# Scores, values, stage: another order of TensorE's work inside each quad of a fused cross-attention and MLP kernel

**Profile.** One profiled execution on the slowest core, in us unless ns is written; L12 is line 12 of the kernel. 1 busy time (PEld: TensorE's weight loads), 2 busy tenths in 40 slices (PEclk: granted clock), 3 DMA queues, 4 the chain that ended last, 5 costly groups with the idle time before them and its releaser, 6 DMA issues.

```text
span 954.3 us, 20640 instructions
## 1 busy us (share of the span) xinstructions
PE 872.8 (91%) x7826; PEld 313.2 (33%) x7826; DVE 530.5 (56%) x1668; ACT 812.0 (85%) x884; POOL 183.4 (19%) x220
## 2 busy tenths in 40 slices
PE   6199999999999999999999999999999999999982
PEld 5033333333333333333333333333333333333221
DVE  6145564646556465655547465565756556464335
ACT  3079989998988999898899889899998989989980
POOL 0040211203121121302112031211213021220000
PEclk8589999999999999999999999999999999999995
DMA  4987472756547375764737465472657547464000
GB/s 107 164 136 122 88 118 68 128 83 108 110 86 117 73 120 85 111 113 79 118 73 122 79 110 112 83 119 73 117 88 108 112 80 116 85 108 56 2 17 6
DMA packets 99540, 90.65 MB, mean 95 GB/s; under 512 B 25587, under 2 KB 95828, under 8 KB 99412
## 3 DMA queue, kind: packets, MB, share of 16 engines
q1 hardware_dynamic: 81574, 84.73, 50.0%
q10 hardware_dynamic: 16320, 3.94, 3.4%
q0 software_dynamic: 1536, 0.54, 0.4%
HBM read 60.04 MB, written 25.18 MB: 89 GB/s over the span
## 4 chain that ended last, share of the span: by engine, by line
PE 63%; ACT 15%; DVE 10%; issue 4%; DVEq 4%; DMA 2%; ACTq 1%; SPq 0%; POOLq 0%; POOL 0%
PE acc L650 28%; PE scores L634 16%; ACT probs L503 14%; PE stage L547 6%; PE stage L556 5%; DVEq L865 2%; PE stage L663 2%; DVE k_span L859 1%; PE stage L572 1%; PE stage L678 1%; DVE gate_act L1051 1%; DVE reach L862 1%; PE stage L719 1%; ACT gate_tanh L508 1%; PE stage L579 1%
## 5 line engine op out<-in xcount | busy, mean ns | idle before, releaser
L503 ACT ACTIVATE probs<-scores 128x1024 f32<-128x1024 f32 (+1 forms) x832 | 788.3, 1040 | 102.7 <-PE scores L634 90.6
L650 PE MATMUL acc<-probs,v_ones 128*18 128x512 f32 (+1 forms) x3328 | 444.3, 602 | 0.6 <-issue 0.3
L634 PE MATMUL scores<-q_rows,k_rows 50*128 50x256 bf16 (+1 forms) x3328 | 266.2, 274 | 38.0 <-DMA q_rows<-s_scratch 16.9
L634 PEld LDWEIGHTS scores<-q_rows,k_rows 50*128 50x128 bf16 (+1 forms) x3328 | 125.1, 96 | 420.2 <-ACT probs L503 346.7
L650 PEld LDWEIGHTS acc<-probs,v_ones 128*18 128x18 f32 (+1 forms) x3328 | 58.8, 96 | 96.0 <-issue 49.2
L830 DVE TENSOR_SCALAR_CACHE_REDUCE k<-stage 128x512 f32<-128x512 f32 (+1 forms) x60 | 34.4, 573 | 100.2 <-PE stage L547 100.2
L432 POOL TENSOR_TENSOR rstd<-var_eps,minus_half 128x2 f32<-128x2 f32 x32 | 22.5, 702 | 331.4 <-DVE var_eps L885 331.4
L456 POOL TENSOR_TENSOR k_rest<-k,k_parts 128x512 f32<-128x512 f32 (+1 forms) x45 | 50.7, 1127 | 122.8 <-DVEq L1046 116.5
L874 DVE COPY v_ones<-stage 128x256 f32<-128x256 f32 (+1 forms) x120 | 39.1, 367 | 42.8 <-PE stage L556 42.7
L547 PE MATMUL stage<-y_t,kv_sb 97*128 97x512 f32 (+1 forms) x120 | 59.1, 575 | 0.6 <-DVEq L1104 0.5
L556 PE MATMUL stage<-kv_sb,y_t 97*128 97x128 f32 (+1 forms) x390 | 58.6, 289 | 0.0
(11 more groups left out here) (124 smaller groups left out, 610.3 us busy)
## 6 DMA issues: line engine op xcount, KB each, us to landing
k_rows<-k_scratch SPq DMA_DIRECT2D x192, 128.0 KB, 4.7
k_rows<-k_scratch SPq DMA_DIRECT2D x96, 144.2 KB, 5.4
k_scratch<-k_parts SPq DMA_DIRECT2D x32, 384.0 KB, 3.0
y_t<-ctx_t SPq DMA_DIRECT2D x15, 600.4 KB, 4.8
k_scratch<-k_parts SPq DMA_DIRECT2D x16, 432.8 KB, 3.2
q_rows<-q_scratch SPq DMA_DIRECT2D x96, 64.0 KB, 2.3
q_scratch<-q_parts SPq DMA_DIRECT2D x16, 192.0 KB, 4.9
x_in<-x SPq DMA_DIRECT2D x16, 128.0 KB, 4.7
```

The costliest lines, as they stand in the source:

```text
L503: act.activation(probs[0:n, probs_slot(par, u), :], scores[0:n, SLOTS[par][u], :], ACT.Exp, scale=SCORE_SCALE).then_inc(exped, 1)
L634: last = pe.matmul(scores[0:KEYS[t], SLOTS[par][u], a * BANK + i * SQ:a * BANK + (i + 1) * SQ], k_rows[rows, par, p, t * P:t * P + KEYS[t] ...
L650: last = pe.matmul(acc[32 * c:32 * c + VW, :], v_ones[0:n, par, t, g * STRIPS + c, :], pair, start=(t == 0), stop=(t == TILES - 1))
```

**Timings so far.**

| | before |
|---|---|
| median of 3 runs | 951.82 us (950.72 to 953.68) |
| profiled execution, its own time | 956.12 us |
| its span | 954.3 us |
| PE busy | 872.8 us (91%) |
| ACT busy | 812.0 us (85%) |
| DVE busy | 530.5 us (56%) |
| granted TensorE clock, mean | 0.965 |
| chain that ended last | PE 63%, ACT 15%, DVE 10% |
| exponential of a unit (L503) | 832 of 1040 ns |
| VectorE's product with up (L1059) | 30 of 692 ns |
| VectorE's copy of `acc` (L977) | 32 of 692 ns |

**Task.**

```python
# x: 16 x 256 x 128, ctx: 16 x 1601 x 96, 16 heads of 8, inner width 512
def xattn(x, y):
    q, k, v = heads(x @ wq + bq), heads(y @ wk + bk), heads(y @ wv + bv)
    attn = softmax(q @ k.T / sqrt(8))            # per head: 256 x 1601
    return merge(attn @ v) @ wo + bo
def ffn(x):                                      # act_quant, weight_quant: round to 8 bits, to -1/0/1
    gate, up = silu(bitlinear(x, w_gate)), bitlinear(x, w_up)
    return bitlinear(gate * up, w_down)
x = x + xattn(layernorm(x), ctx)
x = x + ffn(layernorm(x))
```

**Modification.** The call of `values` moves from behind the stage steps to directly behind the scores, in every odd unit. TensorE's part of the branch (`exact_maximum`) moves from behind the values of unit 33 to behind those of unit 35, ahead of that unit's stage step. The order of work on ScalarE and VectorE is as before.

```diff
                 for u in range(UNITS):
                     score_unit(b, par, u)
-
+                    if u % 2 == 1:
+                        k = u // 2 - LAG
+                        if k >= 0:
+                            values(b, par, k)
+                        elif not is_first(b):
+                            values(b - 1, 1 - par, QUADS + k)
+                    if prep and u == STAGE_AT["flag"] + 2:
+                        exact_maximum(n, 1 - par, stage_use(b, "flag") + 1)
                     for i in range(len(CHUNKS)):
                         if prep and u == STAGE_AT[f"k{i}"]:
                             make_k(n, i, stage_use(b, f"k{i}"))
...
                         if mlp and u == STAGE_AT[f"up{t}"]:
                             make_up(f, t, stage_use(b, f"up{t}"))
-                    if u % 2 == 1:
-                        k = u // 2 - LAG
-                        if k >= 0:
-                            values(b, par, k)
-                        elif not is_first(b):
-                            values(b - 1, 1 - par, QUADS + k)
-                    if prep and u == STAGE_AT["flag"]:
-                        exact_maximum(n, 1 - par, stage_use(b, "flag") + 1)
```

**Effect.** New time over old: 1.0553, so slower.

The changed kernel took 1005.46 us in the median of 4 runs (1002.24 to 1012.15), the kernel before 952.75 us beside it: a ratio of 1.0553, 95% interval 1.0519 to 1.0587, or 52.7 us more. The profiled execution took 1005.95 us, its span is 1004.1 us (before 954.3), and the mean granted clock is 0.951 (before 0.965).

The account below looks back on a forecast made before the run. TensorE was taken to bound the kernel in quads with a stage step. Waits of 18, 13 and 7 us less 4 us saved gave +34 us, trimmed a little for existing waits: 983 us, range 958 to 1000 us.

Parts of the forecast that it names:

- Values wait for the copy of `acc` behind down: Unit 3: VectorE copies `acc` only after taking down, so the values wait 1.3 us in 14 batches, 18 us.
- The same behind up0: Unit 29: up0's product and the copy outlast the scores, 0.9 us of waiting in 15 batches, 13 us.
- The sum: All terms together: +34 us, a little of it falling into waits that exist already, hence 983 us.
- The later gates, 7 us: Second gate's matmul comes 0.98 us later, after ScalarE reaches the tanh: 0.5 us in 15 batches, 7 us.
- The branch, 4 us saved: TensorE's 0.58 us branch wait, 8 us over the batches, is halved by the flag being ready a quad earlier.

**Why the direction was right and the size was not.**

The forecast was 983 us with 1000 us as the upper end; the kernel took 1005.5. The main cause of the longer time is two waits of the values, each for a copy of `acc` that VectorE makes behind a stage result, and the half clock behind some of them: with both copies moved ahead, 48.3 of the 52.7 us went. Point by point:

- **Values wait for the copy of `acc` behind down: right.** The argument was that VectorE empties the down result before it copies `acc`, and that only scores are left to cover both. Forecast: 1.3 us in 14 batches, 18 us. Measured: 1.39 us in most of 15 batches, 21.4 us in all.
- **The same behind up0: right.** Forecast 0.9 us in 15 batches, 13 us; measured 0.84 us, 13.1 us. That this and the point above are the main cause is shown, not argued: with both copies moved ahead of those takes on VectorE, TensorE's order left as changed, the kernel took 957.15 us. With the copy behind down early alone it took 973.65 us, with the other alone 987.80 us.
- **What the waits cost: the step that failed.** The sum counted each wait at its own length, 31 us for both, and then took a little off, since some should fall into waits that were there already. The lengths add up to 34.5 us in the trace, and the two early copies gave back 48.3 us. The rest, 13.8 us, is mostly the clock: behind some of these gaps TensorE ran at half the clock, so its busy time rose from 872.8 to 890.6 us for the same matmuls, and fell by 12.9 us, to 877.7, with the copies early. The sum took every matmul at its old duration and had no term for that, though the trace of the kernel before already held two stretches at half the clock, 6.8 us, behind waits of 0.66 and 0.79 us. Nor was there anything to take off: TensorE's wait for up0's gate did go (9.4 to 0.2 us), but its scores waited that much longer for ScalarE (10.9 to 23.1 us).
- **The later gates, 7 us: the wait is there, its price in time was not shown.** The forecast was that the second gate's matmul comes behind the moment at which ScalarE reaches its tanh. (It put the chain's turn to ScalarE at that tanh; in the trace of before it comes one exponential earlier, at 527.82 us.) ScalarE waits 0.46 us for each of the two gates of a batch, 13.3 us in all, and TensorE's way from gate1 to v2 grew from 3.70 to 4.30 us. Yet with the tanh one exponential later, on top of the early copies, the kernel took 957.74 us against 957.15. The way from v2 to up1 grew by as much as that from gate1 to v2 fell (2.76 to 3.37 us), and up0 waited for its gate again, 9.2 us in all.
- **The branch, 4 us saved: too little in the trace, for a reason that I had not seen.** I counted half of 0.58 us per batch, thinking that the jump itself must cost and the flag's earliness would save the rest. In the changed kernel the whole gap is gone (from the flag's step to v1 it took 2.22 us, now 1.68 us, in the median). Earliness alone saves nothing: with the old order and the branch a quad later behind scores, the time was the same (953.84 us) and 8.9 us stood in front of v1. In the old order with the branch behind the values of unit 35, and so with the flag made a quad earlier, the gap goes too. Its worth in the total stays open, since that last kernel also moved VectorE's branch and took 960.69 us.

With the early copies the new order is 0.3% slower than the old one (1.0033, 1.0007 to 1.0058). What it saves at the branch and what it loses at the gates, each about 0.6 us per batch, come close to cancelling; that reading of the remainder is argued from the trace, not tried. The sum had 3 us for the two together, 7 less 4, and about 3 us remained; neither term held by itself, so that agreement is luck.

**What to carry to other kernels.**

When one engine's order changes, look for every buffer that another engine empties in a fixed order of its own: the new order sets what must come first there, and its list has to be changed with it. A stage step that merely uses time between two uses of a bank may be the cover that the bank's copy needs. Where a new idle gap appears on TensorE, price it at more than its length if the trace shows the granted clock falling behind gaps, and look at busy time for the same matmuls to see it.

**What the hardware showed that I had not expected.**

- The granted clock fell to half behind single gaps of 0.84 to 1.9 us. In one place it was 1.00 up to the gap and 0.50 in the 5.7 us behind 1.3 us without a matmul, with the values at 1.91 instead of 1.05 us; in another batch a gap of 1.7 us left it at 1.00. Nothing in the runs tells which gap it will be. Of the two levels, 0.50 is 1.2 GHz and 1.00 is 2.4 GHz. The Trainium skill, page "TensorE: Matmul & The Clock Gate", part 1, names these two levels and says that the gate sets them by how busy TensorE has lately been; the trace agrees with the two levels, 0.50 and 1.00, in these stretches.
- A branch on TensorE left it idle for about 0.6 us behind a pair of score units (0.54 us of matmuls), even with the flag made a quad earlier, and not at all behind a quad of values (0.98 us) with the flag as early: 8.9 us in 15 branches of one run against none in the other.
